# Output projection in five sliding sweeps instead of four fixed groups

### What does this kernel compute?

```python
# layer 0, attention stand-in and feed-forward, summed over "pairs" of 256 contraction rows
approx_out = approx_up @ local_approx_output.T
for idx in range(6):
    dterm = exp(log|delta| * (idx + 1) - discount[idx])          # sign and mask left out here
    approx_out += (dterm * approx_up) @ fuse_weight[:, :, idx].T
ffn_out = (silu(h @ ffn_gate_w.T) * (h @ ffn_up_w.T)) @ ffn_down_w.T
x = layernorm(x + approx_out + ffn_out)                          # over 4096 features
# layer 1
x = layernorm(x + (x @ W_base.T + b_base + top-2 LoRA experts))
```

### What does the change do?

The 67 pairs are now taken in five sweeps over the 16 row pairs (80 visits). The run of pairs of a visit no longer has fixed ends: from row pair to row pair its ends move up, so that row pair 0 takes pairs 0 to 6 in the first sweep and row pair 15 takes 0 to 17. Every row pair still gets each of the 67 pairs once. A visit has as many units as its run needs at up to five pairs a unit. A pair is loaded when its place is free, and not earlier than 14 units ahead of its first use. The first ten blocks to centre are loaded by GpSimd's queue between the weights of the last five visits, the other 22 on the same queue behind the last unit, where SyncE's queue loaded all 32.

```diff
-GROUPS = [(0, 17), (17, 34), (34, 51), (51, 67)]
+ENDS = ((7, 18), (19, 31), (35, 46), (51, 59), (67, 67))
+NV = len(ENDS) * (OC // 2)
+LEAD = 14
+def visit(n):
+    sweep, op = n // OP, n % OP
+    end = lambda s: ENDS[s][0] + ((ENDS[s][1] - ENDS[s][0]) * op + (OP - 1) // 2) // (OP - 1)
+    return list(range(end(sweep - 1) if sweep else 0, end(sweep)))
...
+    for n in range(NV):
+        first = len(units)
+        run = visit(n)
+        parts = -(-len(run) // NKMAX)
+        for q in range(parts):
+            prs = run[len(run) * q // parts:len(run) * (q + 1) // parts]
...
+    cen_at = {mps[MP_O[NV - 5 + i]]["first"]: 2 * i for i in range(5)}
+    CEN_LAST = max(g for g in range(KP) if g % NMV >= 13)
...
-            E.wait_ge(pe_done, P(("p", ulast + 1, "M6")))
-            for k in range(KC):
-                if k >= 10:
-                    E.wait_ge(dve_done, V(("cen", k - 10)))
-                if k == KC - 2:
-                    E.wait_ge(acc_out[0], 16 * NO // 2)
-                    E.wait_ge(acc_out[1], 16 * NO // 2)
-                E.dma_start(cen(k), acc_row(k)).then_inc(cen_in[k % 10], 16)
...
+            def centre_load(k):
+                n = NV - OP + k // 2
+                if k >= 10:
+                    E.wait_ge(dve_done, V(("cen", k - 10)))
+                else:
+                    E.wait_ge(pe_done, P(("p", last_use[CEN_LAST], "M6")))
+                E.wait_ge(acc_out[n % 2], 16 * (n // 2 + 1))
+                E.dma_start(cen(k), acc_row(k)).then_inc(cen_in[k % 10], 16)
...
-                    pg = g - NMV
-                    gi = next(i for i, (a, b) in enumerate(GROUPS) if a <= pg < b)
-                    m = mps[MP_O[gi * OP + OP - 1]]
-                    u = next(x for x in range(m["first"], m["last"] + 1) if pg in units[x]["pairs"])
-                behind.setdefault(u, []).append(g)
+                    free = last_use[g - NMV]
+                behind.setdefault(max(free + NR, first_use[g] - LEAD), []).append(g)
...
+                if NU + NR <= u < NU + NR + 6:
+                    j = u - NU - NR
+                    for k in range(10 + 4 * j, min(14 + 4 * j, KC)):
+                        centre_load(k)
                 weights(u)
-                for g in behind.get(u - NR, []):
+                if u in cen_at:
+                    centre_load(cen_at[u])
+                    centre_load(cen_at[u] + 1)
+                for g in behind.get(u, []):
...
-                        if mp["kind"] == "o" and mp["idx"] == 0:
-                            for g in un["pairs"]:
+                        for g in un.get("pairs", ()):
+                            if first_use[g] == u:
                                 E.wait_ge(mv_in[g % NMV], 16 * (g // NMV + 1))
```

More of the change, by code:

```diff
@@ L55, in make_pairs @@
         mps.append(dict(kind=kind, idx=idx, first=first, last=len(units) - 1))
[L56 to L65, removed]
+    for n in range(NV):
[4 more added lines that the diff above has]
+            prs = run[len(run) * q // parts:len(run) * (q + 1) // parts]
+            units.append(dict(mp=len(mps), q=q, nk=len(prs), slots=[g % NMV for g in prs],
+                              pairs=prs, off=off))
+            off += 128 * 4 * len(prs) * 128
+        mps.append(dict(kind="o", idx=n % OP, n=n, first=first, last=len(units) - 1))
     cunits = []
@@ L114, in build_once @@
     last_at = {m["last"]: i for i, m in enumerate(mps)}
+    first_use, last_use = {}, {}
+    for u, un in enumerate(units):
+        for g in un.get("pairs", ()):
+            first_use.setdefault(g, u)
+            last_use[g] = u
+    cen_at = {mps[MP_O[NV - 5 + i]]["first"]: 2 * i for i in range(5)}
+    CEN_LAST = max(g for g in range(KP) if g % NMV >= 13)
     stage = {}
@@ L256, in bank_free, with acc_row @@
                 E.wait_ge(dve_done, V(("rd", j, prod)))
+        def acc_row(k):
+            return accd[k // 2, :, (k % 2) * T:(k % 2 + 1) * T]
         def sync(E):
@@ L275, in acc_load @@
                     E.dma_start(dst, accd[op]).then_inc(acc_in[n % 2], 16)
-            NO = 4 * OP
             E.wait_ge(act_done, A(("cast", SP_ - 1, NTERM - 1)))
@@ L282, in sync @@
             acc_load(1)
-            for n in range(NO):
+            for n in range(NV):
                 E.wait_ge(dve_done, V(("acc", n, 3)))
@@ L286, in sync @@
                     acc_out[n % 2], 16)
-                if n + 2 < NO:
+                if n + 2 < NV:
                     E.wait_ge(acc_out[n % 2], 16 * (n // 2 + 1))
-                    if n >= 3 * OP:
+                    if n >= NV - OP:
                         E.wait_ge(act_done, A(("lsq", n, 1)))
                     acc_load(n + 2)
-            def acc_row(k):
-                return accd[k // 2, :, (k % 2) * T:(k % 2 + 1) * T]
-            ulast = mps[-1]["first"]
-            E.wait_ge(pe_done, P(("p", ulast + 1, "M6")))
-            for k in range(KC):
-                if k >= 10:
-                    E.wait_ge(dve_done, V(("cen", k - 10)))
-                if k == KC - 2:
-                    E.wait_ge(acc_out[0], 16 * NO // 2)
-                    E.wait_ge(acc_out[1], 16 * NO // 2)
-                E.dma_start(cen(k), acc_row(k)).then_inc(cen_in[k % 10], 16)
-            E.wait_ge(act_done, A(("lsq", NO - 1, 1)))
+            E.wait_ge(act_done, A(("lsq", NV - 1, 1)))
             for o in range(4):
@@ L374, in gpsimd @@
                 if g < NMV:
-                    u = a_last["first"] + min(g // 4, 3)
+                    free = a_last["first"] + min(g // 4, 3)
                 else:
-                    pg = g - NMV
-                    gi = next(i for i, (a, b) in enumerate(GROUPS) if a <= pg < b)
-                    m = mps[MP_O[gi * OP + OP - 1]]
-                    u = next(x for x in range(m["first"], m["last"] + 1) if pg in units[x]["pairs"])
-                behind.setdefault(u, []).append(g)
+                    free = last_use[g - NMV]
+                behind.setdefault(max(free + NR, first_use[g] - LEAD), []).append(g)
             for q in range(4):
@@ L419, in ln1_stats @@
                         ins = E.matmul(pb[7][32 * k:32 * k + 32, :], ones_s[:, :], lst(s, k),
-                                       start=(n == 3 * OP and c == 0), stop=(n == 4 * OP - 1 and c == 1))
+                                       start=(n == NV - OP and c == 0), stop=(n == NV - 1 and c == 1))
                     done(ins, ("lstat", n, c))
@@ L453, in tensor @@
                     done(ins, ("p", u, name))
-                if mp["kind"] == "o" and un["q"] == 1 and mp["n"] > 3 * OP:
+                if mp["kind"] == "o" and un["q"] == 1 and mp["n"] > NV - OP:
                     ln1_stats(mp["n"] - 1)
-            ln1_stats(4 * OP - 1)
+            ln1_stats(NV - 1)
             E.wait_ge(act_done, A(("st4", 1)))
@@ L582, in scalar @@
                         done(E.activation(tblk(j, k), tblk(j, k), AF.Silu), ("silu", mp["idx"], b))
-                if mp["kind"] == "o" and mp["gi"] == 3:
+                if mp["kind"] == "o" and mp["n"] >= NV - OP:
                     n = mp["n"]
@@ L586, in scalar @@
                         s = (2 * n + c) % 2
-                        if 2 * n + c >= 2 * 3 * OP + 2:
+                        if n > NV - OP:
                             E.wait_ge(pe_done, P(("lstat", n - 1, c)))
@@ L592, in scalar @@
                         done(E.activation(lst(s, 2, 2), src, AF.Square), ("lsq", n, c))
-            E.wait_ge(pe_done, P(("lstat", 4 * OP - 1, 1)))
+            E.wait_ge(pe_done, P(("lstat", NV - 1, 1)))
             done(E.copy(st4, pb[7][:, :]), ("st4", 1))
```

### What did one profiled run look like?

The page is one execution under the profiler, slowest core; times in us unless marked ns, Lnnn a source line. Parts: engine busy times, 40 slices in busy tenths (PEclk is TensorE's granted clock), DMA queues, the critical chain, the costliest instruction groups (busy, mean ns, idle before and its releaser), DMA issues.

```text
span 4622.8 us, 53964 instructions; the slowest of 8 cores (4582.3 to 4622.8 us)
## 1 busy us (share of the span) xinstructions
PE 4277.9 (93%) x19276; PEld 1909.0 (41%) x19668; DVE 2412.7 (52%) x4003; ACT 587.9 (13%) x839; POOL 478.1 (10%) x828
## 2 busy tenths in 40 slices
PE   4999999999999999999799989988998999889992
PEld 2444444444444444444344434433443344334441
DVE  4766775555555555555355445544553445452226
ACT  0212121111111111111000000000000112112221
POOL 3000000000000000001000100010001000000004
PEclk8999999999999999999899989999999799999996
DMA  8666665555555555556877887787778677776555
GB/s 124 147 138 122 138 150 107 103 111 103 108 107 104 112 104 103 111 103 146 223 179 159 207 219 158 180 214 191 179 160 233 149 161 163 190 192 141 124 105 218
DMA packets 164466, 691.90 MB, mean 150 GB/s; under 512 B 18408, under 2 KB 26864, under 8 KB 149744
## 3 DMA queue, kind: packets, MB, share of 16 engines
q0 software_dynamic: 115200, 426.49, 52.2%
q1 hardware_dynamic: 49008, 261.93, 15.1%
HBM read 900.10 MB, written 153.22 MB: 228 GB/s over the span
## 4 chain that ended last, share of the span: by engine, by line
PE 85%; DMA 8%; DVE 3%; issue 2%; POOL 1%; ACT 1%; SPq 0%; DVEq 0%; POOLq 0%; ACTq 0%
PE pb L450 75%; PE pb L499 9%; DMA raw<-wstream 3%; DMA mv<-bpairs 2%; DMA mv<-xT 1%; DMA mv<-accd 1%; DMA bpairs<-mv 1%; POOL mv L407 1%; POOL mv L409 1%; PE pb L505 0%; ACT mv L569 0%; DVE aq L683 0%; PE pb L478 0%; PE pb L512 0%; DVE tb L703 0%
## 5 line engine op out<-in xcount | busy, mean ns | idle before, releaser
L450 PE MATMUL pb<-mv,sums 128*128 128x512 bf16 x11993 | 2779.2, 384 | 178.3 <-DMA mv<-bpairs 77.7
L450 PEld LDWEIGHTS pb<-mv,sums 128*128 128x128 bf16 x12240 | 1204.7, 99 | 1655.0 <-issue 286.8
L450 PE MATMUL pb<-mv,raw 128*128 128x512 bf16 x4798 | 1169.9, 385 | 49.8 <-DVE aq L773 39.4
L639 DVE TENSOR_TENSOR sums<-raw 128x512 bf16<-128x512 bf16 x600 | 257.2, 429 | 1649.6 <-DMA raw<-wstream 956.5
L352 POOL DMA_DIRECT2D raw<-wstream x668 | 353.6, 529 | 4057.5 <-PE pb L450 3493.1
L450 PEld LDWEIGHTS pb<-mv,raw 128*128 128x128 bf16 x4896 | 484.7, 99 | 643.9 <-issue 97.7
L578 ACT COPY tb<-pb 128x512 f32<-128x512 f32 x450 | 261.5, 585 | 3089.2 <-PE pb L450 3068.2
L499 PE MATMUL pb<-mv,raw 128*128 128x512 bf16 x1884 | 417.9, 379 | 3.3 <-ACT tb L605 1.4
L640 DVE TENSOR_TENSOR sums<-raw 128x1024 bf16<-128x1024 bf16 x600 | 417.1, 695 | 0.0
L642 DVE TENSOR_TENSOR sums<-raw 128x1024 bf16<-128x1024 bf16 x600 | 417.1, 695 | 0.0
L499 PEld LDWEIGHTS pb<-mv,raw 128*128 128x128 bf16 x1920 | 185.4, 98 | 227.9 <-issue 8.7
(11 more groups left out here) (117 smaller groups left out, 1396.5 us busy)
## 6 DMA issues: line engine op xcount, KB each, us to landing
raw<-wstream POOLq DMA_DIRECT2D x612, 512.0 KB, 5.7
accd<-aq SPq DMA_DIRECT2D x64, 1024.0 KB, 6.8
bpairs<-mv SPq DMA_DIRECT2D x67, 896.0 KB, 4.6
mv<-bpairs POOLq DMA_DIRECT2D x67, 896.0 KB, 31.2
aq<-accd SPq DMA_DIRECT2D x48, 1024.0 KB, 8.1
raw<-wstream POOLq DMA_DIRECT2D x48, 640.0 KB, 7.8
aq<-xT SPq DMA_DIRECT2D x16, 1024.0 KB, 8.0
mv<-accd SPq DMA_DIRECT2D x32, 512.0 KB, 17.8
```

The costliest lines, as they stand in the source:

```text
L450: ins = E.matmul(pb[BANK[name]][:, :], wsrc[:, ii * 128:(ii + 1) * 128], mvb(s, xi), start=(first and ii == 0), stop=(last and ii == nk - 1))
L639: done(tt(sumb(u, nk, 0), rawb(u, nk, 0), rawb(u, nk, 3), ALU.add), ("sum", u, 0))
```

### How long did it take before?

| what | value |
|---|---|
| time, median of 3 runs | 4742.71 us (4631.04 to 5368.52) |
| the profiled execution's own time | 4624.44 us |
| its span, slowest core | 4622.8 us |
| spans of the 8 cores | 4582.3 to 4622.8 us |
| TensorE busy | 4277.9 us, 93% of the span |
| VectorE busy | 2412.7 us, 52% |
| start to start of two units of 49 matmuls inside a sweep | 10.79 us |
| output projection, first to last matmul | about 2197 to 3997 us |
| `accd<-aq` store, 1,024 KB, issue to landing | 6.8 us |
| `aq<-accd` load, 1,024 KB, issue to landing | 8.1 us |
| `mv<-bpairs` load, 896 KB, issue to landing | 31.2 us |

### What was predicted before the run?

The prediction took TensorE to bound the kernel where the change acts. Seams 70, entry 12 and centring 6, less 8 for short visits, gave 80 us off 4631: 4551 us, range 4500 to 4615.

### What happened to the run time?

Change in run time: -1.5%.

The kernel with the change took 4560.49 us (median of 4 runs, 4537.71 to 4562.0). The runs of the kernel before, beside which it is compared, lie at 4613.9 and 4631.04 us; its other two, 4742.71 and 5368.52 us, belong to a slower state of the chip, in which the cores of one die show a lower granted clock, and are left out. The ratio of the times is 0.9845, 95% interval 0.981 to 0.9879: some 72 us or 1.6% faster, within 2%. The forecast was 4551 us, 4500 to 4615.

A forecast was written before the change was run, and what follows sets the result against it.

The forecast's parts named there:

- Seams: 26 us each, of which 70 of 78 us in all would go: At three seams fetching 17 new pairs at once, TensorE loses 78 us (60 idle, rest lower clock); sliding brings back 70.
- Banks that wait for the accumulator, up to 10.3 us each: At the seams, part of TensorE's idle time, behind the fetch itself, is banks waiting for the accumulator, up to 10.3 us each.
- The forecast's slower case: Every added visit pays the longest accumulator wait: 16 x 10.3 = 165 us against 88 gained, 4708 us; chance of slower 0.07.
- Spread loads land in time and cost little: In the sweeps, runs slide about one pair a visit; each fetch has about a visit of lead and should land within it.
- Sixteen more visits with 32 MB more traffic would mostly hide: In the projection, a visit of 13 pairs (20 us) covers VectorE's ten or eleven operations behind it (about 7 us).
- Entry, 12 us less, as the first visit asks for 7 pairs and not 17: At the projection's entry TensorE waits 27.5 us for pairs; asking for 7 pairs instead of 17 saves 12 us.
- 8 us more for the short visits: Visits of 7 and 8 pairs (11 to 12 us) don't cover accumulator store and load (6.8, 8.1 us) plus VectorE's work.
- Centring, 6 us less for ten loads moved ahead: In the hand-over to centring TensorE waits 18.6 us for blocks; moving ten of 32 loads ahead saves a third, 6 us.

### Why the forecast of 4551 us came close to the measured 4560

**Main cause.** The kernel is faster because its pair loads no longer come 17 at a time. With centring loaded as before, it took 4551.37 us with sliding runs, and 4618.95 us, a ratio of 1.0 to the kernel before, with five sweeps of fixed runs of 13 or 14 pairs. Matmuls 1000 to 6500 of the projection would take about 1190 us at the pace that TensorE keeps where nothing holds it up (107.9 us for 500; about 111 in the last sweep). Before they took 1308 us, so the bursts cost 118 us. With the change they took 1239, so 49 us are left. Without any pair load past the first 19 they took 1200.5: 39 of the 49 are the pair loads', and 10 are not.

**How a late transfer reaches TensorE.** Lines from the timeline of the kernel with the change (start, duration, what, and in brackets the idle time before it and what ended it):

```profile
3202.45 0.54 POOL L376 DMA_DIRECT2D mv<-bpairs  x1
...
3206.12 0.32 SPq L297 DMA_DIRECT2D aq<-accd  x1
3207.97 0.53 POOL L360 DMA_DIRECT2D raw<-wstream  x1 [4.99 <-PE pb L472]
...
3219.49 0.49 DVE L661 TENSOR_TENSOR sums<-raw 128x640 bf16<-128x640 bf16 x1 [6.03 <-DMA raw<-wstream]
...
3223.18 0.68 DVE L795 TENSOR_TENSOR aq<-aq,pb 128x512 f32<-128x512 f32 x1
3224.01 2.32 PE L472 MATMUL pb<-mv,raw 128*128 128x512 bf16 x10 [2.33 <-DVE aq L795]
```

A pair load and an accumulator load are issued within 4 us, and weights behind them, which take 11.4 us to land. VectorE works in program order: it waits 6.03 us for weights to form their sums, and only then reads the banks of the visit that has ended. TensorE waits 2.33 us for one of these banks. The wait is put down to line 795, but what was late is a DMA. With the accumulator's transfers cut to a quarter, the waits for banks between 2300 and 3700 us fall from 37.3 to 3.6 us.

**Seams: 26 us each, of which 70 of 78 us in all would go.** The forecast held that at the three seams of the kernel before, where 17 new pairs are loaded at once, TensorE loses 26 us each, and that runs which slide bring 70 of these 78 us back. The mechanism held and the size did not. The term was read from three windows of 60 us, and a seam is wider. The pace was a little off as well: 0.22 us a matmul came from 49 matmuls in 10.79 us, but at the 0.2158 us that the trace shows these are 50. The trace before, in stretches of 100 us around two seams, where 456 matmuls are recorded in one that nothing disturbs:

```profile
2600.00:2700.00 100.00, 71.22 (x297) 0.83 0.94 263
2700.00:2800.00 100.00, 96.74 (x436) 0.98 0.74 170
2900.00:3000.00 100.00, 99.53 (x456) 1.00 0.76 165
3000.00:3100.00 100.00, 91.29 (x417) 0.99 0.82 197
3100.00:3200.00 100.00, 76.71 (x312) 0.84 0.87 235
```

179 and 183 matmuls are missing, at 0.22 us some 39 and 40 us a seam. Over all three the cost was 118 us.

**Banks that wait for the accumulator, up to 10.3 us each.** This reading was wrong. Lines from the timeline of the kernel before, at the first seam:

```profile
2647.25 0.42 DVE L639 TENSOR_TENSOR sums<-raw 128x512 bf16<-128x512 bf16 x1 [16.11 <-DMA raw<-wstream]
...
2651.42 1.01 PE L450 MATMUL pb<-mv,raw 128*128 128x512 bf16 x2 [10.32 <-DVE aq L773]
```

VectorE waited 16.11 us for weights before it could read the bank; it is the path told above, with 17 pair loads in place of one. The forecast's slower case, 16 added visits that pay 10.3 us each, rested on this wait. It did not come.

**Spread loads land in time and cost little.** This is the main step that failed. They do land in time, and no wait on a pair is left, but they cost 39 us through late weights; the forecast left 8 for all that stays at the seams. Not all were spread either: three groups of three or four loads that are still issued together cost 20 of the 39. The two errors nearly cancel: 118 less 49 is 69 us, where 70 was forecast. In all the forecast counted 80 us off 4631; the times with the change lie some 72 us below those before, the two profiled executions by 64.6. That the time came so close is luck.

**Sixteen more visits with 32 MB more traffic would mostly hide.** Right for VectorE's work: without pair loads matmuls 1000 to 6500 take some 10 us more than undisturbed, which is hardly more than two executions of one program differ by (8 us). The traffic is a part of what makes the pair loads dear.

**Entry, 12 us less, as the first visit asks for 7 pairs and not 17.** The first 250 matmuls are 12.5 us faster, but the number of pairs is not the whole reason: with 13 pairs in the first visit they took 87.6 us, with 7 and the same centring loads 86.9. The wait on pairs has gone, and another has come:

```profile
2239.54 0.43 DVE L661 TENSOR_TENSOR sums<-raw 128x512 bf16<-128x512 bf16 x1 [15.31 <-DMA raw<-wstream]
...
2243.71 3.57 PE L472 MATMUL pb<-mv,raw 128*128 128x512 bf16 x8 [18.65 <-DVE aq L795]
```

**8 us more for the short visits.** Matmuls 250 to 1000 are 8.8 us slower, as forecast. With the accumulator's stores at a quarter 6.6 us come back, which bears out that the short visits wait for its transfers.

**Centring, 6 us less for ten loads moved ahead.** This step failed too. Compared with the kernel that has these loads put back alone, TensorE's hand-over is 12.2 us shorter and the projection's end 11.6 us longer. The time shows no gain: with them put back the ratio was 0.9861 against 0.9845, each inside the other's interval.

**The DMA queue.** My first explanation of what the spread loads cost was the order in GpSimd's queue. With the pair loads on ScalarE's queue the kernel took 4566.87 us, not less than 4559.87. The Trainium skill states in "DMA: Bandwidth & Descriptors", section "Issuing engines are not separate DMA queues", that DMAs of the scalar, sync and gpsimd engines run on the same 16 DMA engines and interleave. By that rule another queue should bring nothing, and the run agrees. Fewer bytes brought 43 us between matmul 1000 and 6500.

What stays open: whether the limit is in the DMA engines or in the memory behind them was not told apart; nor why some single loads cost up to 2 us and others none.

### What carries over to other kernels?

When a buffer's whole content is replaced at a stage's joint, let the window slide so that one block is replaced a visit, and look at the issues for groups that remain; spare places alone help little if they are filled in a burst. Price a joint by what is missing over the whole stretch that it disturbs, not by the idle time in its middle. A load moved ahead can be paid for by whoever loads there, as with centring (12.2 us won, 11.6 lost), so look at both sides before counting its gain.

### What had not been expected of the hardware

Five or six loads of 896 KB issued together, for places not needed for another 14 units, cost 12 to 16 us each time: the steps of 500 matmuls around them took 119.9, 124.9 and 119.6 us, and 107.9, 108.5 and 107.9 with the same loads one a visit. In one stretch of 100 us at a mean DMA share of 0.92 (235 GB/s) the change lost 4% of its matmuls, and at 0.77 (176 GB/s), with the accumulator's bytes cut, it lost none. The share alone does not decide: the fixed sweeps with spread loads lost none either in a stretch at 0.94 and 228 GB/s (465 matmuls in 100 us). The first two stretches, from 2700 us, first the change and then the run with the cut:

```profile
2700.00:2800.00 100.00, 97.71 (x447) 1.00 0.92 235
```

```profile
2700.00:2800.00 100.00, 100.00 (x464) 1.00 0.77 176
```
